# The values product of a windowed attention, cut into pieces of 64 queries and 64x64 tiles

**Profiler page.** One profiled execution on the slowest core, in us unless ns is written; L12 is line 12 of the kernel. 1 busy time (PEld: TensorE's weight loads), 2 busy tenths in 40 slices (PEclk: granted clock), 3 DMA queues, 4 the chain that ended last, 5 costly groups with the idle time before them and its releaser, 6 DMA issues.

```text
span 3989.3 us, 86187 instructions
## 1 busy us (share of the span) xinstructions
PE 3650.1 (91%) x29054; PEld 2445.8 (61%) x29054; DVE 3076.4 (77%) x11272; ACT 2259.0 (57%) x6991; POOL 1440.9 (36%) x1739
## 2 busy tenths in 40 slices
PE   7999999999999999989989978988887999899955
PEld 5777777777777776666654433334555666555533
DVE  6888888888888886667769996776885787778761
ACT  5888888888888883237754433433333222367611
POOL 2444444444444440015528865541100000222117
PEclk8999999999999998979999999999996999789958
DMA  3000000000000002211000000000000000000013
GB/s 126 2 2 2 2 2 2 2 2 2 2 2 2 2 2 76 89 36 65 2 1 0 0 11 1 1 0 1 1 1 33 1 1 1 1 33 2 22 58 49
DMA packets 30867, 64.09 MB, mean 16 GB/s; under 512 B 3424, under 2 KB 19808, under 8 KB 29152
## 3 DMA queue, kind: packets, MB, share of 16 engines
q1 hardware_dynamic: 24288, 52.29, 3.7%
q0 software_dynamic: 6144, 6.30, 0.9%
HBM read 49.93 MB, written 8.65 MB: 15 GB/s over the span
## 4 chain that ended last, share of the span: by engine, by line
PE 67%; DVE 18%; issue 6%; ACT 5%; POOL 2%; DMA 1%; DVEq 0%; POOLq 0%; ACTq 0%; SPq 0%
PE ps L494 8%; PE ps L176 8%; PE ps L531 8%; PE ps L518 6%; PE ps L473 5%; PE ps L1647 3%; PE ps L1618 3%; PE ps L1616 3%; PE ps L2258 2%; PE ps L2271 2%; DVE gbbc L2310 2%; PE ps L987 2%; DVE gbbc L2299 2%; DVE gbbc L2305 2%; PE ps L951 2%
## 5 line engine op out<-in xcount | busy, mean ns | idle before, releaser
L618 DVE CUSTOM_DVE_ANT_0 T<-ps,C 128x128 f32<-128x128 f32 x2048 | 450.8, 285 | 0.0
L711 ACT ACTIVATE T<-T 128x128 f32<-128x128 f32 x1024 | 397.6, 392 | 45.3 <-DVE T L638 45.3
L711 ACT ACTIVATE W<-T 128x128 f32<-128x128 f32 x1024 | 397.3, 392 | 23.8 <-DVE T L638 23.8
L494 PE MATMUL ps<-T 64*64 64x192 f32 (+2 forms) x8192 | 354.0, 296 | 15.8 <-DVE T L618 15.8
L531 PE MATMUL ps<-W,gbbc 128*64 128x256 f32 x3072 | 359.8, 383 | 0.0
L494 PEld LDWEIGHTS ps<-T 64*64 64x64 f32 x8192 | 271.2, 134 | 127.0 <-issue 106.2
L628 DVE COPY_PREDICATED W<-gbbc,ps 128x512 f32<-128x512 int32 x512 | 342.1, 720 | 3.0 <-PE ps L176 2.4
L800 POOL TENSOR_TENSOR W<-W,T 128x512 f32<-128x512 f32 x256 | 260.9, 1040 | 155.6 <-DVE T L645 155.6
L800 POOL TENSOR_TENSOR T<-T 128x512 f32<-128x512 f32 x256 | 260.9, 1040 | 148.6 <-DVE T L645 148.6
L176 PE MATMUL ps<-C,T 128*128 128x128 f32 (+1 forms) x1620 | 262.5, 299 | 50.7 <-DVE T L307 19.1
L1214 POOL TENSOR_TENSOR QK<-T,QK 128x512 fp32r<-128x512 f32 x128 | 161.9, 1275 | 381.2 <-ACT T L1174 264.1
(11 more groups left out here) (418 smaller groups left out, 8843.5 us busy)
## 6 DMA issues: line engine op xcount, KB each, us to landing
T<-crow_dram SPq DMA_DIRECT2D x128, 128.0 KB, 3.0
W<-in_l1f_dram SPq DMA_DIRECT2D x1, 6152.0 KB, 18.7
W<-in_l0a_dram SPq DMA_DIRECT2D x1, 5172.5 KB, 25.4
W<-in_l2f_dram SPq DMA_DIRECT2D x1, 3160.0 KB, 10.3
W<-in_l3f_dram SPq DMA_DIRECT2D x1, 3076.0 KB, 10.7
W<-in_sm_dram SPq DMA_DIRECT2D x1, 2729.0 KB, 9.3
W<-in_l0f_dram SPq DMA_DIRECT2D x1, 2256.0 KB, 30.0
X<-in_x_dram SPq DMA_DIRECT2D x1, 2048.0 KB, 8.1
```

The costliest lines, as they stand in the source:

```text
L494: m = e.matmul(o[64 * x:64 * x + 64, k1:k2], q[r, 256 * c + 128 * qt + 64 * x:256 * c + 128 * qt + 64 * x + 64], kt[r, k0 + k1:k0 + k2], s ...
L618: done(e.tensor_tensor_reduce(sm[:, at:at + 128], src, m, 1.0, -3.0e38, ALU.add, ALU.max, mx[:, col:col + 1]), s["masked"], x == (3 if ban ...
L711: done(e.activation(a.Pr[i % 4][:, at:at + w_], a.Sm[i % 2][:, at:at + w_], ACT.Exp, bias=a.ngs[i % 4][:, c:c + 1], scale=a.scale, accum_o ...
```

**Timings so far.**

| what | value |
|---|---|
| time, median of 3 | 3995.61 us (3995.51 to 3999.49) |
| time of the profiled execution | 3991.23 us |
| its span | 3989.3 us |
| TensorE busy | 3650.1 us, 91% |
| VectorE busy | 3076.4 us, 77% |
| ScalarE busy | 2259.0 us, 57% |
| values (L531) on TensorE | 3072 instructions, mean 383 ns |
| scores (L494) on TensorE | 8192 instructions, mean 296 ns |

**Task.**

```python
q = (x @ Wq.T + bq).reshape(B, S, H, HD).transpose(0, 2, 1, 3)
...
scores = jnp.einsum('bhqd,bhkd->bhqk', q, k) * scale
allowed = (qi >= kj) & (qi - kj < WINDOW)
scores = jnp.where(allowed[None, None], scores, neg)
logits = jnp.concatenate([scores, sink], axis=-1)
probs = jax.nn.softmax(logits, axis=-1)[..., :-1]
o = jnp.einsum('bhqk,bhkd->bhqd', probs, v)
o = o.transpose(0, 2, 1, 3).reshape(B, S, H * HD)
return o @ Wo.T + bo
```

**Modification.** values() takes a whole group instead of a unit. For each unit it first multiplies the pieces of 64 queries that see all 128 keys of a part, in tiles of 128 rows. The pieces that see only 64 keys come after that, in tiles of 64x64, lower rows for one unit and upper rows for the other, which write different banks. Two counts of a new semaphore, "beats", keep the two row halves from writing one bank at once. Both units are reported ready at the end. The part that ScalarE writes is now the first of PT instead of the last.

```diff
+    a.s |= again(k, "soft", summed=("gather", u), beats=("sel", 2 * a.groups))
...
-    def values(i):
-        v, pt, bank = a.va[i // 4 % a.nv], a.PT[i % 2], a.Ob[i % 2]
-        g0 = 64 * (i // 2 % 2)
-        e.wait_ge(*s["odd"](2 * i + 2))
-        e.wait_ge(*s["even"](i + 1))
-        for c in range(3):
-            x = pt[:, 512 * c:512 * c + 512].rearrange("p (a r q) -> p r a q", a=2, r=2)
-            at, tile = (256, c) if c < 2 else (0, 0)
+    def values(n):
+        i, j, g0 = 2 * n, 2 * n + 1, 64 * (n % 2)
+        v, low, high = a.va[n // 2 % a.nv], slice(0, 64), slice(64, 128)
+
+        def whole(u):
+            pt, bank = a.PT[u % 2], a.Ob[u % 2]
             for r in range(2):
-                done(e.matmul(bank[64 * r:64 * r + 64, at:at + 256], v[:, 128 * tile + g0:128 * tile + g0 + 64], x[:, r],
-                              start=(c != 1), stop=(c != 0)), s["values"], c == 2 and r == 1)
+                x, o = pt[:, 64 + 128 * r:], bank[64 * r:64 * r + 64, 64:512]
+                e.matmul(bass.AP(o.tensor, o.offset, [list(o.ap[0]), [192, 2], [128, 2], [1, 64]]), v[:, g0:g0 + 64],
+                         bass.AP(x.tensor, x.offset, [list(x.ap[0]), [448, 2], [256, 2], [1, 64]]), start=True, stop=False)
+            for r in range(2):
+                x = pt[:, 1024:1536].rearrange("p (a r q) -> p r a q", a=2, r=2)[:, r, :, 64:128]
+                o = bank[64 * r:64 * r + 64, 256:512].rearrange("p (a q) -> p a q", a=2)[:, :, 64:128]
+                e.matmul(o, v[:, 128 + g0:192 + g0], x, start=False, stop=False)
+
+        def half(u, part, tile, rows, q, last, *ends):
+            pt, at = a.PT[u % 2], 256 if part else 0
+            for r in range(2):
+                x = pt[rows, 512 * part:512 * part + 512].rearrange("p (a r q) -> p r a q", a=2, r=2)[:, r, :, 64 * q:64 * q + 64]
+                o = a.Ob[u % 2][64 * r:64 * r + 64, at:at + 256].rearrange("p (a q) -> p a q", a=2)[:, :, 64 * q:64 * q + 64]
+                m = e.matmul(o, v[rows, 128 * tile + g0:128 * tile + g0 + 64], x, start=False, stop=last)
+                for end in ends:
+                    done(m, s[end], r == 1)
+
+        for u in (i, j):
+            e.wait_ge(*s["odd"](2 * u + 2))
+            e.wait_ge(*s["even"](u + 1))
+            whole(u)
+        half(i, 0, 0, low, 0, False)
+        half(j, 1, 0, high, 1, False, "beats")
+        half(i, 2, 1, low, 0, False, "beats")
+        e.wait_ge(*s["beats"](2 * n + 1))
+        half(j, 0, 0, low, 0, False)
+        e.wait_ge(*s["beats"](2 * n + 2))
+        half(i, 1, 0, high, 1, True, "values")
+        half(j, 2, 1, low, 0, True, "values")
...
-            values(2 * leaving)
-            values(2 * leaving + 1)
+            values(leaving)
...
-            e.copy_predicated(a.PT[t % 2][:, 512 * j:512 * j + 512].rearrange("p (h w) -> p h w", h=4),
+            e.copy_predicated(a.PT[t % 2][:, 512 + 512 * j:1024 + 512 * j].rearrange("p (h w) -> p h w", h=4),
...
-        e.activation(a.PT[i % 2][:, 1024:1536], a.Tb[i % 2][1][:, :], ACT.Copy, bias=0.0, scale=1.0).then_inc(s["even"].sem, 1)
+        e.activation(a.PT[i % 2][:, 0:512], a.Tb[i % 2][1][:, :], ACT.Copy, bias=0.0, scale=1.0).then_inc(s["even"].sem, 1)
...
-        e.memset(pt[:, 0:1024], 0.0).then_inc(s["zero"].sem, 1)
+        e.memset(pt[:, 512:1536], 0.0).then_inc(s["zero"].sem, 1)
```

More of the change, by code:

```diff
@@ L420, in attention_plan @@
                even=u, odd=2 * u, values=u, o=u, side=len(a.uses), free=len(a.uses), out=a.groups, y=NB, yread=NB, x=NB)
-    a.s |= again(k, "soft", summed=("gather", u))
+    a.s |= again(k, "soft", summed=("gather", u), beats=("sel", 2 * a.groups))
     return a
```

**Effect.** Run time stayed within half a per cent, down by 0.48%.

| kernel | median | lowest to highest | runs |
|---|---|---|---|
| before | 3995.51 us | 3981.65 to 3999.85 | 9 |
| changed | 3979.9 us | 3961.99 to 3984.61 | 9 |

The ratio is 0.9952, with a 95% interval of 0.9934 to 0.9971: 12 to 26 us are gained. The nine changed runs fall into two groups, 3962 to 3967 us at a mean granted clock of 0.946 to 0.948 over the whole program and 3980 to 3985 us at 0.940 to 0.943, and the median is the lowest run of the upper group. The profiled execution of the changed kernel took 3963.82 us (span 3961.9), which is near the low end of its nine, so its span says more than the median would. What the change did is read from its own stage. These lines give the first and last output product (L518) in the trace, before and after; between them lie 127 rounds.

The account below looks back on a forecast made before the run. TensorE bounds the first attention; values shrink by 0.2 to 0.3 us per round, a ScalarE ring holds back perhaps half, leaving about 0.12 us over 128 rounds, 15 us: 3980 us, range 3952 to 4014.

Parts of the forecast that it names:

- TensorE bounds the stage: First attention: TensorE is busy 198.52 of 200 us at clock 1.00, and the chain of waits runs through it alone.
- Values fall from 2.74 us per round to about 2.5, by 0.2 to 0.3: First attention's values() per round: 2.74 us to about 2.5, up to 35 us gained if nothing else binds.
- The two waits for "beats" cost 0.1 to 0.3 us: In values(), TensorE's waits for its own beats drain part of its pipeline twice, estimated at 0.1 to 0.3 us.
- The time of a record is the same wherever it stands: Sum for values(): 114 ns per 256-column instruction, 41 ns in 64x64 tiles as in scores, about 1.37 and 0.98 us.
- A ring through ScalarE of about 11.0 us gives back about half: ScalarE copy, weights, query copy, TensorE projection, scores, values: about 11.0 us per round, holding back perhaps half the gain.
- The late release alone leaves TensorE unhindered; it binds once values shrink: ScalarE's query copy slips to about 812.35; TensorE wants its bank at 812.42, or 0.25 earlier once values shrink.
- The strongest way to slower: Full drain per beats wait, values near 2.8 us, late copies stalling 0.15 us per round: about 4020 us; slower chance 0.27.

**Why the prediction was right, and where a step of it missed.**

The forecast was 3980 us (3952 to 4014), 15 us faster; the median was 3979.9, 15.6 us below the kernel before. **The main cause: TensorE bounds this stage, and the half-empty pieces of values in 64x64 tiles, two row halves at once, save 0.32 us of its chain per round, of which ScalarE's late query copy takes back 0.15.** The stage shrank by 17.7 us over its 127 rounds, from 1420.6 to 1402.9 us. With the half pieces put back into 128-row tiles the kernel took 3995.69 us (stage 1423.5) and the gain was gone; with the query copy moved ahead of ScalarE's copy of the transposed weights the changed kernel took 3953.59 us (stage 1386.4).

That the median met the forecast within 0.1 us is luck: the measured gain has an interval of 12 to 26 us, and two errors in the terms, a saving of 0.32 us per round where 0.2 to 0.3 was forecast and a loss of 0.15 where half of that was, partly cancel.

- *TensorE bounds the stage.* Right. It was busy 198.52 of 200 us at a granted clock of 1.00 before and 198.18 at 1.00 after, and its shorter work became shorter rounds, 11.13 to 10.95 us.
- *Values fall from 2.74 us per round to about 2.5, by 0.2 to 0.3.* Nearly: they took 2.57, 0.17 less. The whole pieces, in 128-row tiles, were put at 1.37 us and took 0.58 + 0.22 + 0.43 + 0.22 = 1.45. The pieces in 64x64 tiles were put at 0.98 us and 0.1 to 0.3 for the waits, and took 1.12.
- *The two waits for "beats" cost 0.1 to 0.3 us.* Right, at the low end: about 0.11 us. With the whole pieces' second matmuls put between the half pieces, so that the waits found their count reached, the 24 half-piece records took 1.16 us with two changes of tile height in them, 0.86 without these; in the changed kernel they take 1.12 with one change, 0.97 without it.
- *The time of a record is the same wherever it stands.* This is the step that missed. The sum took 41 ns a record from scores and 114 ns from the old values, and both hold the cost of a change between 128-row and 64-row tiles, which was given no term. Four records of values of one shape take 0.58 us in the first unit, behind scores, which are 64x64 tiles, and 0.43 in the second, behind 128-row tiles; the scores behind values take 1.30 us where values end in 128-row tiles and 1.15 where they end in 64x64 tiles. So a change costs 0.15 us. The changed kernel has as many of them around values as the kernel before, two, but the second moved from the end of values to the start of the half pieces. Hence values themselves gain only 0.17 us, and the scores behind them, which the forecast left alone, 0.15. With two more changes, put in together with the covered waits, values took 2.77 us, the stage 1408.6 us instead of 1386.4, and the kernel 3981.47 us instead of 3953.59. The Trainium skill, in "TensorEngine Tiling (Array Packing)", Key Properties, says that changing the tiling mode, not just the tile, drains TensorE; these runs agree, at about 0.15 us for each change.
- *A ring through ScalarE of about 11.0 us gives back about half.* Right. The copy of values moved to the joint end of both units and waited 1.71 us instead of 0.61; ScalarE used up its other idle time (0.29 and 0.21 us) and its query copy still ended too late, so that TensorE's next weight load sat idle for 0.29 us and the chain lost 0.15, of 0.32. ScalarE's 4.58 us and TensorE's 6.37 us make up the round of 10.95. The forecast had 0.12 us left per round; 0.17 were left in a steady round and 0.14 on average over the stage.
- *The late release alone leaves TensorE unhindered; it binds once values shrink.* Right, if narrowly: the prediction had the query copy end at 812.35 and the bank wanted at 812.42, or 0.25 earlier with shorter values. The kernel before with both units reported at the end took 3988.13 us, ratio 0.9989 (0.9979 to 0.9999), stage 1422.9 us. There the weight load came 0.13 us late, and 0.01 of it showed. With the 64x64 tiles TensorE needs 0.15 us less between the values' report and that load (the scores at 1.15 instead of 1.30), the load came 0.27 us late, and 0.15 showed. My later expectation that the joint end alone would cost 13 to 25 us was wrong. Neither part makes the wait alone.
- *The strongest way to slower: a full drain at each wait, values at 2.8 us and late copies that stall TensorE by 0.15 us, with 4020 us.* The stall came, at 0.15 us. Values did not: 2.57 us, and 2.77 only in the kernel with two more changes of tile height.

What stays open: the 0.11 us of the "beats" waits is a difference of two kernels and not a run without them in the same order. The cost of a change of tile height is read from 64x64 tiles against tiles of 128 rows alone; a change of width alone was not tried.

**What to carry to other kernels.**

Splitting a half-empty product into 64x64 tiles of two independent units pays when TensorE bounds the stage, and the tiles should be put next to other work in tiles of the same height, since each change of height cost about 0.15 us here. Before you take the time of a record from a trace, look whether such a change is in it. When two results are reported together instead of one after the other, follow the engine that consumes them to the next thing that it must free: here one reordering on ScalarE, worth nothing before, was worth 16.5 us in the stage after. A late release costs nothing until it comes later than the lead that the weight load behind it has.

**What the runs showed of the hardware that I had not expected.**

- Changing between 64x64 tiles and tiles of 128 rows on TensorE cost about 0.15 us each way: 0.58 against 0.43 us for four records of values of one shape, 1.30 against 1.15 us for the same scores.
- 64x64 tiles gain on 128-row tiles less than twofold. The 24 half-piece records of 128 columns took 1.31 us in 128-row tiles, 55 ns each; in 64x64 tiles they took 0.97 us without the change of height, 40 ns each, and 36 ns each where the waits for "beats" were covered. Four of the six pieces use the lower rows and two the upper, so the halves cannot overlap all the time. Scores took 1.15 us for 32 records of 64 to 192 columns behind tiles of the same height, 36 ns each. The same page of the Trainium skill, Restrictions and Gotchas, says that different row tiles cannot access one PSUM bank at the same time and that software must keep them apart; the change does that with its two units in two banks, and no run here tried it otherwise.
- A late semaphore for a weight load is free up to a point: 0.13 us late cost nothing to speak of in the chain (0.46 against 0.45 us for the projection), 0.27 us late cost 0.15.
